# Expert tiles of a mixture-of-experts layer: 71 in place of 72

**Profile.** How to read it: one execution, slowest core, us unless ns; L and a number is a source line. 1 busy time by engine, 2 the same in 40 slices (tenths; PEclk the granted TensorE clock), 3 DMA queues, 4 the chain that set the end, 5 groups by cost and what they waited for, 6 DMA issues and landing times. The chain is left out here.

```text
span 1612.2 us, 32910 instructions
## 1 busy us (share of the span) xinstructions
PE 1467.3 (91%) x8665; PEld 1183.1 (73%) x8666; DVE 1038.8 (64%) x3154; ACT 763.8 (47%) x2010; POOL 645.4 (40%) x834
## 2 busy tenths in 40 slices
PE   5999999999999999968999799997764999999997
PEld 4888888887878788746777677777763777777775
DVE  5777777777877777756888888887663233333222
ACT  3877777777777777743222323311332323323332
POOL 2111111111111111015888368863664555555553
PEclk9999999999999999989999999995556999999999
DMA  7444433333433343545111431104973555555652
GB/s 204 117 111 106 100 81 98 79 99 100 104 100 99 96 104 92 174 179 209 56 55 47 156 127 54 52 26 145 214 168 79 100 100 97 97 100 101 104 101 42
DMA packets 89729, 172.24 MB, mean 107 GB/s; under 512 B 26336, under 2 KB 26336, under 8 KB 88608
## 3 DMA queue, kind: packets, MB, share of 16 engines
q1 hardware_dynamic: 59840, 115.12, 27.0%
q0 software_dynamic: 18176, 35.80, 12.4%
q10 hardware_dynamic: 11616, 20.27, 4.2%
HBM read 78.10 MB, written 44.79 MB: 76 GB/s over the span
## 5 line engine op out<-in xcount | busy, mean ns | idle before, releaser
L1159 PE MATMUL ps_y<-pairs,taps 128*128 128x288 f32 x1280 | 311.6, 406 | 7.7 <-DVE prods L1293 4.5
L1159 PEld LDWEIGHTS ps_y<-pairs,taps 128*128 128x128 f32 x1280 | 242.7, 190 | 76.2 <-issue 9.4
L867 ACT ACTIVATE probs<-neg_scores,neg_max 128x256 f32<-128x256 f32 x512 | 255.3, 505 | 25.6 <-DVE neg_max L670 25.5
L670 DVE CUSTOM_DVE_ANT_0 neg_scores<-ps_scores,alibi 128x256 f32<-128x256 f32 x512 | 194.8, 418 | 88.9 <-PE ps_scores L536 60.7
L877 ACT ACTIVATE probs_t<-ps_probs_t 128x512 f32<-128x512 f32 x208 | 124.0, 596 | 127.4 <-PE ps_probs_t L547 127.4
L1641 POOL DMA_INDIRECT out<-y_row,back x72 | 113.2, 1572 | 170.4 <-DMA out<-y_row,back 137.2
L547 PE MATMUL ps_probs_t<-ident,probs 128*128 128x128 f32 x1024 | 157.1, 277 | 10.3 <-ACT probs L867 10.3
L418 POOL COPY inv_wide<-inv_sum 128x512 f32<-128x512 f32 x32 | 20.6, 673 | 319.2 <-DVE inv_sum L686 319.2
L2044 DVE TENSOR_TENSOR st_lo<-ps_x,st_hi 128x512 fp32r<-128x512 f32 x72 | 49.8, 692 | 145.9 <-ACT st_hi L1816 145.8
L1198 ACT ACTIVATE q_ring<-q_g 128x512 f32 (+1 forms) x64 | 40.2, 630 | 216.6 <-DVE ps_y L1286 204.8
L547 PEld LDWEIGHTS ps_probs_t<-ident,probs 128*128 128x128 f32 x1024 | 122.7, 142 | 24.5 <-ACT probs L867 9.8
(11 more groups left out here) (201 smaller groups left out, 3553.9 us busy)
## 6 DMA issues: line engine op xcount, KB each, us to landing
q_stack<-q_hi SPq DMA_DIRECT2D x128, 128.0 KB, 2.3
k_stack<-k_hi SPq DMA_DIRECT2D x128, 128.0 KB, 2.3
taps<-kernel_pad SPq DMA_DIRECT2D x64, 256.0 KB, 3.1
x_in<-in_x SPq DMA_DIRECT2D x16, 512.0 KB, 3.4
q_stack<-q_lo SPq DMA_DIRECT2D x64, 128.0 KB, 2.3
k_stack<-k_lo SPq DMA_DIRECT2D x64, 128.0 KB, 2.3
x_rows<-x_mid SPq DMA_DIRECT2D x16, 512.0 KB, 3.0
ctx_g<-in_ctx_t SPq DMA_DIRECT2D x2, 4096.0 KB, 12.3
```

The lines of the kernel that those rows point to most:

```text
L670: last = dve.tensor_tensor_reduce(neg_scores[h % 2][:, tt, :], ps_scores[h % 2][:, tt, :], alibi[h % 2][:, P - P * tt:P - P * tt + T], -Q_ ...
L867: last = act.activation(probs[h % 2][:, tt, :], neg_scores[h % 2][:, tt, :], ACT.Exp, bias=neg_max[par][:, h, tt:tt + 1], scale=-1.0, accu ...
L1159: last = pe.matmul(ps_y[par][:, lc, :].rearrange("p (b q) -> p b q", b=GB)[:, :, 0:PAIRS], taps[r][:, block_cols:block_cols + P], pairs[r] ...
```

**Starting point.**

| | before |
|---|---|
| time, median of 3 | 1608.37 us (1607.4 to 1611.5) |
| span of the profiled execution | 1612.2 us |
| mean granted TensorE clock | 0.941 |
| TensorE busy | 1467.3 us (91%) |
| VectorE / ScalarE / GpSimd busy | 1038.8 / 763.8 / 645.4 us |
| scatters of the expert tiles (L1641) | 72, mean 1572 ns on GpSimd |

**Reference program.**

```python
h = layernorm(x).reshape(4096, 512)
probs = softmax(h @ router_gate.T)                       # 8 experts
scores, idx = top_k(probs, 2); scores /= scores.sum(-1)
for each pair (token, expert e, score):                  # 8192 pairs, sorted by expert
    inter = h[token] @ expert_gate_up[e]                 # 512 -> 2 x 256
    hid   = inter[1::2] * silu(inter[0::2])
    out[token] += score * (hid @ expert_down[e])         # 256 -> 512
out += x
```

**Modification.** The list of tiles keeps its 72 places. The last round runs eleven tiles on every engine instead of twelve, what works ahead stops at the new end, and the last wait expects one scatter less from the last of the four buffers.

```diff
         ROUTE_OPS = 24
+        LAST_ROUND = RING - 1
...
                     else:
-                        for r in range(per_round):
+                        for r in range(per_round if k == 0 else LAST_ROUND):
                             emit(k, r, k == n - 1)
...
             def exists(last, r, ahead):
-                return not (last and r + ahead >= RING)
+                return not (last and r + ahead >= LAST_ROUND)
...
                 for i in range(BUFS):
-                    sp.wait_ge(y_scattered[i], N_TILES // BUFS * 16)
+                    sp.wait_ge(y_scattered[i], (N_TILES // BUFS - (i >= BUFS - (RING - LAST_ROUND))) * 16)
```

**Outcome.** About level: a run takes 0.28% less time than it did.

Over 13 executions of each kernel the median is 1605.99 us after the change (1602.13 to 1609.38) and 1611.5 us before it (1606.83 to 1612.97). The ratio recorded for the executions is 0.9972, interval 0.9960 to 0.9983: the kernel is faster by 0.28%, or 4.5 us of 1611.5 (2.7 to 6.4 us). It is not the quotient of the two medians; these lie 5.5 us or 0.34% apart, inside the same interval.

What follows compares the result with a forecast made beforehand. The prediction took TensorE to set the pace in the expert loop, at 5.13 us a tile. Removing one full step with the tail unchanged gave 1608.37 - 5.13 = 1603.2 us, 8 times in 10 between 1601.0 and 1606.0 us.

Steps and rivals of the forecast that it cites:

- a tile costs its TensorE step whatever its rows hold: Expert loop: TensorE is busy throughout, so each tile, even one of free rows, costs 5.13 us.
- the short last step of 4.69 us: Step into the last tile, where no later tile is transposed; it recurs one tile earlier, so a full 5.13 us vanishes.
- the tail stays: Down matmuls, weighting and scatter behind the last tile: unchanged, as the new last scatter also lands in 2.7 us.
- My later expectation of 4.4 us more: Experiments' forecast for the end after a real last tile: scatter landing in 4.8 us not 2.7, after another such one.
- The sum: Whole kernel: 1608.37 us less one full tile step of 5.13 us gives 1603.2 us, 0.32% less.
- the starting value: Time of the whole kernel before the change, taken as 1608.37 us; three executions before lay 4.1 us apart.
- The verdict: Whole kernel: faster by over 0.3% at 0.56, within 0.3% at 0.42, slower at 0.02; called close to a toss.
- the moved code could stall the seams between rounds: Expert loop: shorter programs move code, five seams stall 1.35 us each, adding 6.8 us for 1610.0; slower given 0.02.
- the smaller price: Experiments' rival for the expert loop: part of a step is given back, so a tile is worth 4.5 us; no chance given.

**Why the prediction was right in its mechanism and missed in its verdict.**

The main cause of the measured outcome is one step of TensorE less. In the expert loop TensorE is busy for 60.00 of 60.00 us at full granted clock, one tile takes 5.13 us of it although a tile of free rows adds nothing to the output, and the loop with 71 tiles is 5.13 us shorter in the trace: 353.35 us in place of 358.48 from the second tile's gate and up matmuls to the last tile's. The timed executions give 0.28% less (interval 0.17 to 0.40%), or 4.5 us (2.7 to 6.4), which holds the 5.13.

- That a tile costs its TensorE step whatever its rows hold: right. With four tiles of free rows less the loop was 20.51 us shorter, with twelve less 61.52 us, 5.13 a tile both times, and of these twelve eight were tiles with real pairs. Timed, twelve tiles less gave 62.3 us (59.2 to 65.2). With a last tile whose load, gather and scatter were left out, but whose matmuls were kept, the loop took 358.45 us as before; with one that kept them and lost eleven of twelve gate and up matmuls and half of the down work, the last weighing and the last scatter came 2.75 us sooner.
- That the short last step of 4.69 us moves one tile up and a full step goes: right. The last step after the change is 4.69 us again.
- That the tail stays: right, 15.46 us from the last gate and up to the end, against 15.60. But the reason given for it, that the new last tile too has only free rows whose scatter lands in 2.7 us, was not what decided it. With 68 tiles the last one holds real rows, its scatter took 4.9 us to land, and the tail was 15.63 us all the same. My later expectation of 4.4 us more for such a tail, for a longer landing and a wait on the scatter before, was wrong in both parts: the scatter did not wait, and SyncE's final wait grew by 2.1 us without moving the end, because GpSimd's closing instruction, 6.58 us before and 6.53 us with 68 tiles, ended later still.
- The sum: 1608.37 - 5.13 = 1603.2 us. The 5.13 was sized right; the starting value was not, and it is the term that failed. It was the median of three executions, and over thirteen the kernel before took 1611.5 us, 3.1 more. The measured 1605.99 us lies 0.01 us inside the range, which ended at 1606.0: that is luck.
- The verdict: faster by over 0.3% was called the likeliest, at 0.56, on 0.32%. The measured gain is 0.28%, within 0.3%. This step failed too: a forecast 0.3 us past the bound (5.13 against 0.3% of 1608.37, 4.83 us) was given more than half, though the prediction itself called the verdict close to a toss, and executions of one kernel lie up to 7 us apart. The interval covers both sides of the bound, and the two medians alone would give 0.34%, so the executions cannot tell whether the true gain is 0.32% or less, and no mechanism decided the verdict.
- That the moved code could stall the seams between rounds, 1.35 us at each of five, for 1610.0 us: it did not. A loop of whole steps, 5.13 us a tile in every count tried, leaves no room for a stall. The 1.35 us were also misread: they are the gap between the first tile's gate and up and the second's, and no stall for code. In the kernel before, TensorE waited there for ScalarE's and VectorE's work on the first tile, and the last 0.44 us were its own transposes:

```profile
1236.79 0.39 ACT silu_g L1823
...
1237.21 0.44 DVE hidden L2038
...
1237.69 0.44 PE ps_ht L1741 x2
```

What stays open is whether a part of the time is given back ahead of the loop. Timed with twelve tiles less, the lower end is 59.2 us, of 62.2 that loop and tail lost in the trace (61.52 and 0.65), so at most 3.0 us over all twelve, if anything. The traces cannot tell: the stretch from the router's load to the second tile took 132 to 142 us in them, in no order with the number of tiles.

**What to carry to other kernels.**

A slot of a statically sized loop that no input can fill costs a full step of the engine that is full; its price is the spacing of two tiles in the chain of waits, and its hidden load, gather and scatter add nothing to it. Ahead of forecasting a gain of a third of a per cent, look at how far executions of the same kernel lie apart: here the price in the trace was exact to 0.03 us, but a verdict at a bound 0.3 us away was a toss. To time so small a step, take it twelve times: one pass of a loop less moved the time by 3.9% and excluded the smaller price that the one-tile change could not.

**What the runs showed that was not expected.**

The end of the program follows the start of the last scatter, and not its landing. From that start to the end of the span it was 6.55 us before, 6.41 after, 6.58 with 68 tiles, 5.90 with 60, 6.42 with the last scatter left out and 6.60 with little TensorE work in the last tile, although the last scatter landed in 2.7 us where its rows were free and in 4.9 where they were real. The last microseconds are those of GpSimd's DRAIN at the close of the last block: it began 0.2 us ahead of the last scatter, lasted 6.58, 6.41, 6.53, 5.92, 6.42 and 6.58 us in these six traces, and in each ended last of all engines, 0.2 to 0.3 us ahead of the end. What it does in that time, and why it was shorter with 60 tiles, is not shown.

A scatter of free rows is not free. The transfers from 1598 us to the end of the kernel before, which are three such scatters:

```profile
DMA packets 432, 0.00 MB, mean 0 GB/s; under 512 B 432, under 2 KB 432, under 8 KB 432
...
out<-y_row,back POOLq DMA_INDIRECT x3, 2.7
```

They moved nothing that shows in the bytes, yet held GpSimd for 1.54 us each, as the real ones do (1.54 to 1.61), and took 2.7 us to land. The Trainium skill, page "DMA: Bandwidth & Descriptors", section "Anatomy of one DMA — SWDGE (gpsimd) path", puts the fixed part of such a transfer at about 2.0 us and says that it does not depend on the size; the trace agrees that such a part remains, but it is 2.7 us with no bytes here, 0.7 us above the page's figure, and 2.2 us less than with the rows of a real tile.

The stretch from the router's load to the second tile took 141.62, 132.32, 134.51, 137.54, 134.18 and 137.71 us in the six traces (before, after, 68 tiles, 60 tiles, little TensorE work, no load and scatter), though no edit changed the work in it. The start of that stretch moved by 5.4 us between these traces, and the loop behind it repeats to some hundredths of a microsecond, so this is where they differ most.
